# Skip term and output bias moved into the expert sum; norms, weight split, phases and wave sums redistributed over the engines

## The chip, the cores and the metric

One core of a Trainium2 chip. The metric is the device time of one launch in microseconds (us), lower is better. Engines: TensorE (PE), VectorE (DVE), ScalarE (ACT), GpSimd (POOL) and the DMA queues that SyncE (SP), ScalarE and GpSimd issue.

## What is computed

x is (16, 512, 128) float32, all arithmetic to float32 accuracy.

```python
xn = layernorm(x)                                  # over the last axis, no gain, eps 1e-5
# attention-like part, cumulative sums over the 512 steps of a batch
Bm, Cm = xn @ W_B + b_B, xn @ W_C + b_C            # (128, 128) weights
dt  = softplus((xn @ W_dt1 + b_dt1) @ W_dt2 + b_dt2)
phi = cumsum(omega * dt, axis=1)
mr  = cumsum(Bm * xn * cos(phi), axis=1)
mi  = cumsum(Bm * xn * sin(phi), axis=1)
attn = (Cm * (mr * cos(phi) + mi * sin(phi))) @ W_out + b_out + D * xn
# experts: 8 of them, 128 -> 512 -> 128, the top 2 of a token by softmax gate
p = top-2 of softmax(xn @ Wg + bg), renormalised
ffn = sum_e p[e] * (gelu(xn @ W1[e] + b1[e]) @ W2[e] + b2[e])
out = x + attn + ffn
```

## The kernel before

The state axis lies on the partitions, a batch of 512 steps is one tile of 128x512 (16 of them). Each engine runs one hand-written queue in order; semaphores tie the queues together.

**Front.** x comes in four loads into `acc`. VectorE computes mean and variance (`moments`) and writes normalised rows to `row` (`norm`, L689, one instruction per 128x128 tile, four a batch); GpSimd takes the inverse root (L288). TensorE waits for all constants, sets up (L361 to L365), then per batch transposes (`turn`, L372) and multiplies by the gate weights (`logits`, L377); ScalarE copies the transposed batch to `xnT` (L546). SyncE sends x to `out` (L251), so that everything else is added to it there by DMA.

**Gate and dispatch.** VectorE finds the top two and the class (pair of experts) of each token (L729 to L750); TensorE counts classes (L397, L401); a scan (L770) gives each token its place (`pos`, L781). ScalarE sums squares of the weights (L552, for power-of-two scales) and takes the gate's exp (L558). GpSimd then sends the 64 tiles of `row` to `sorted_rows` in device memory by 64 indirect DMAs (L328). Between them it adds D * xn to `out`, 16 DMAs (`add_skipped`, L321) of what VectorE computed (`skipped`, L847), and ahead of them b_out by one DMA (L315).

**Weights.** ScalarE scales each quarter (L568) and rounds it to float16 (L570); VectorE subtracts to get the low half (L862).

**Phases.** `z` (L408), ScalarE's softplus in four instructions (Abs L579, Relu L581, Exp L584, Ln L586) on two buffers, VectorE per batch: scan (`total`, L871), `turns` (L877), `whole` (L882), `phase` (L884).

**Waves.** Per batch b, in queue order. ScalarE: `waves(b)` (sine L599, Abs L600, cosine L602), `keep_result(b-1)` (L612, waits for the output matmuls, and for all of the skip DMAs), `high`. VectorE, `recall(b)`: p1, p2 (L903, L904), scans m1, m2 (L907, L909), a copy of zeros to `mixed` (L910), q1, q2 (L912, L914), `write(b+1)` (L896), qs (L919), and last the returned value (L922). TensorE: `write_read(b)` (L448, L449), `project(b-1)` (b2 by gates L437, then W_out L441, which waits for the returned value). GpSimd adds the result to `out` (L342). `mixed`, the sum over experts in sorted order, starts as zeros.
From batch 9 on each batch also takes two groups of 512 sorted tokens: load (L264), `turn_group` (L455), `high` (L616), `low` (L928), `keep_goes`. The order ScalarE follows:

```python
for b in range(B + 1):
    if b < B:
        waves(b)
    if b > 0:
        keep_result(b - 1)
```

**Experts.** 27 single items and 64 items of two units; TensorE layers L474 to L476 and L490 to L492, ScalarE gelu (L638, L646), VectorE split and gated sum (L961, L964, L973), then GpSimd's 64 indirect adds of `mixed` to `out` (L350).

## Time and profile before

| | |
|---|---|
| median of three runs | 581.86 us (579.13 to 583.63) |
| the profiled execution | 580.56 us |
| its span | 578.5 us |
| VectorE, TensorE, ScalarE, GpSimd busy | 441.1, 397.2, 339.7, 237.6 us |
| mean granted TensorE clock | 0.834 of full speed |
| chain that ended last | PE 43%, POOL 19%, DVE 18%, issue 12% |

Durations and times below are of this one execution, from the start of its span. A row of the timeline is: start, duration, engine, line, operation, output<-inputs, shapes and count, and in brackets the idle time of the engine before it with what ended it. Durations overlap a little between neighbours, so the cost of an instruction in a full queue is the distance of two starts. PEld is the load of a weight tile, PE the matmul.

### The profile page before, as it was taken

What the parts mean: (1) busy time and instruction counts of PE and PEld (TensorE: products, weight loads), DVE (VectorE), ACT (ScalarE), POOL (GpSimd) and SP (SyncE); (2) the same over time, 40 slices, a digit from 0 to 9 for tenths busy, and PEclk for the clock granted to TensorE, in tenths of its full rate; (3) what the DMA queues carried; (4) which work ended last, traced back from release to release, by engine and by line L of the source; (5) the groups of instructions that cost most, each with busy time, mean ns of one, the idle gap of its engine ahead of it and who ended that gap; (6) DMA issues with size and microseconds to landing.
All of it is one profiled execution on the core that took longest, in us unless ns stands there. A gap on an engine that the chain in (4) does not pass through costs nothing.

```text
span 578.5 us, 11827 instructions
## 1 busy us (share of the span) xinstructions
PE 397.2 (69%) x3392; PEld 297.5 (51%) x3392; DVE 441.1 (76%) x892; ACT 339.7 (59%) x655; POOL 237.6 (41%) x240
## 2 busy tenths in 40 slices
PE   0196220267642158878875888889999999999990
PEld 0063000011230034445654666668999999999980
DVE  5893899799980099999996444447888888888880
ACT  0046219399700223344433766669999999999970
POOL 1640218888888501111101000000655565568884
PEclk9999555675776567887786799999999999999996
DMA  8890195154555542235443000000222322322322
GB/s 272 269 364 13 13 206 126 34 90 81 96 87 89 113 91 36 37 44 106 101 81 65 3 2 2 2 2 2 26 26 29 29 26 26 30 27 24 29 26 23
DMA packets 35306, 39.75 MB, mean 69 GB/s; under 512 B 4336, under 2 KB 21936, under 8 KB 35248
## 3 DMA queue, kind: packets, MB, share of 16 engines
q0 software_dynamic: 17936, 21.28, 26.1%
q1 hardware_dynamic: 15008, 17.14, 9.5%
q10 hardware_dynamic: 2304, 0.58, 0.5%
q8 instruction: 33, 0.54, 0.4%
q14 instruction: 25, 0.20, 0.1%
HBM read 13.53 MB, written 25.46 MB: 67 GB/s over the span
## 4 chain that ended last, share of the span: by engine, by line
PE 43%; POOL 19%; DVE 18%; issue 12%; DMA 3%; ACTq 2%; ACT 1%; POOLq 1%; DVEq 0%
POOL sorted_rows L328 12%; PE ps L474 7%; PE ps L491 6%; PE ps L476 6%; PE ps L490 6%; PE ps L475 6%; PE ps L492 5%; POOL out L350 4%; DMA bgate<-in_L_ffn_bg 3%; POOL out L321 3%; PE ps L377 3%; DVE planes L907 2%; DVE planes L909 2%; DVE planes L919 2%; PE ps L441 2%
## 5 line engine op out<-in xcount | busy, mean ns | idle before, releaser
L638 ACT ACTIVATE exln<-ps,b1T,scl 128x256 f32<-128x256 f32 (+1 forms) x364 | 164.2, 532 | 32.4 <-DVE acc L964 14.6
L350 POOL DMA_INDIRECT out<-shared,goes x64 | 110.8, 1731 | 148.8 <-DVE shared L973 135.1
L490 PE MATMUL ps<-w2h,acc 128*128 x620 | 113.3, 219 | 1.0 <-DVE shared L973 0.8
L491 PE MATMUL ps<-w2l,acc 128*128 x620 | 113.2, 219 | 0.1
L492 PE MATMUL ps<-w2h,acc 128*128 x620 | 113.3, 220 | 0.0
L964 DVE SCALAR_TENSOR_TENSOR acc<-exln,scl,acc 128x1024 f16<-128x1024 f32 (+1 forms) x91 | 102.5, 1127 | 10.1
L474 PE MATMUL ps<-row,w 128*128 128x256 f16 (+1 forms) x364 | 95.5, 262 | 15.7 <-issue 15.7
L476 PE MATMUL ps<-row,w 128*128 128x256 f16 (+1 forms) x364 | 95.7, 263 | 0.0
L475 PE MATMUL ps<-row,w 128*128 128x256 f16 (+1 forms) x364 | 95.1, 261 | 0.1
L328 POOL DMA_INDIRECT sorted_rows<-row,pos x64 | 77.0, 1203 | 32.6 <-issue 18.8
L961 DVE TENSOR_SCALAR acc<-exln,scl 128x512 f16<-128x512 f32 (+1 forms) x91 | 40.7, 448 | 55.2 <-ACT exln L638 55.2
L612 ACT COPY acc<-ps 128x512 f32<-128x512 f32 x16 | 9.3, 583 | 94.5 <-PE ps L441 54.1
L490 PEld LDWEIGHTS ps<-w2h,acc 128*128 128x128 f16 x620 | 60.8, 98 | 4.5 <-issue 1.2
L491 PEld LDWEIGHTS ps<-w2l,acc 128*128 128x128 f16 x620 | 60.7, 98 | 3.6 <-issue 0.3
L492 PEld LDWEIGHTS ps<-w2h,acc 128*128 128x128 f16 x620 | 60.7, 98 | 0.0
L646 ACT ACTIVATE acc<-exln,scl 128x512 f16<-128x512 f32 (+1 forms) x91 | 60.7, 667 | 0.0
L441 PE MATMUL ps<-wO,exln 128*128 128x128 f32 x128 | 35.5, 446 | 35.7 <-DVE exln L922 35.7
L342 POOL DMA_DIRECT2D out<-acc x16 | 13.7, 855 | 104.7 <-ACT acc L612 95.9
L441 PEld LDWEIGHTS ps<-wO,exln 128*128 128x128 f32 x128 | 31.1, 327 | 49.6 <-DVE exln L922 49.6
L408 PE MATMUL ps<-xnT,wdt 128*128 128x512 f32 x32 | 29.2, 1018 | 33.6 <-ACT rbuf L581 30.9
L973 DVE SCALAR_TENSOR_TENSOR shared<-ps,acc,shared 128x128 f32<-128x128 f32 (+1 forms) x155 | 48.0, 344 | 1.4 <-PE ps L492 1.2
L474 PEld LDWEIGHTS ps<-row,w 128*128 x364 | 35.6, 98 | 25.8 <-issue 20.8
(194 smaller groups left out, 689.7 us busy)
## 6 DMA issues: line engine op xcount, KB each, us to landing
out<-acc POOLq DMA_DIRECT2D x32, 256.0 KB, 4.1
acc<-sorted_rows SPq DMA_DIRECT2D x16, 274.0 KB, 3.2
acc<-in_L_attn_x SPq DMA_DIRECT2D x4, 1024.0 KB, 10.9
out<-acc SPq DMA_DIRECT2D x4, 1024.0 KB, 10.9
out<-bout POOLq DMA_DIRECT2D x1, 4096.0 KB, 25.0
shared<-in_L_ffn_W SPq DMA_DIRECT2D x1, 2048.0 KB, 24.8
sorted_rows<-row,pos POOLq DMA_INDIRECT x64, 2.8
out<-shared,goes POOLq DMA_INDIRECT x64
```

Of the source, the lines that this page charges most:

```text
L328: G.indirect_dma_start(sorted_rows, bass.IndirectOffsetOnAxis(ap=pos[:, t:t + 1].bitcast(U32), axis=0), row[:, t, :], None, bounds_check=T ...
L350: G.indirect_dma_start(out, bass.IndirectOffsetOnAxis(ap=goes[:, u:u + 1].bitcast(U32), axis=0), mixed[:, u * D:(u + 1) * D], None, bounds ...
L441: mm = M.matmul(ps[:, 6 + b % 2, j * D:(j + 1) * D], ret[:, b % 2, j:SEQ:TPB], wO[:], start=False, stop=(j == TPB - 1), skip_group_check=True)
L474: M.matmul(o, hi, high, start=True, stop=False, skip_group_check=True)
L475: M.matmul(o, hi, low, start=False, stop=False, skip_group_check=True)
L476: mm = M.matmul(o, lo, high, start=False, stop=True, skip_group_check=True)
L490: M.matmul(o, a, his[c], start=(c == 0), stop=False, skip_group_check=True)
L491: M.matmul(o, a, los[c], start=False, stop=False, skip_group_check=True)
L492: mm = M.matmul(o, b, his[c], start=False, stop=(c == CH - 1), skip_group_check=True)
L638: S.activation(gel[n % 2][:, c, 0:width], flat_ps[:, (2 + 2 * (n % 2)) * 512 + c * width:][:, 0:width], ACT.Gelu, bias=biases[c][:, bass.d ...
L646: S.activation(hh[n % HR][:, 0:2, 0:width], gel[n % 2][:, 0:2, 0:width], ACT.Copy, scale=scl[:, 3:4]).then_inc(hh_act, 1)
L964: V.scalar_tensor_tensor(out=b, in0=g, scalar=scl[:, 3:4], in1=a, op0=ALU.mult, op1=ALU.subtract).then_inc(hl_done, 1)
```

## The change

- b_out (now one row for each expert) is added to b2 on the chip, and `b2diag` is loaded from that sum: the gates of a token add up to one. The DMA of b_out (L315) goes.
- D * xn is no longer added to `out`: GpSimd writes it, in sorted order, as the first value of `mixed` (`start_mixed`). The 16 products (L847), 16 DMAs (L321) and the copies of zeros (L910) go; the dispatch has nothing in between.
- Norm: ScalarE takes two of the four tiles of a batch (Identity with scale and bias; `shift` is -mean * rstd). TensorE turns six batches ahead of the set-up, then makes two batches of logits for each turn until it has caught up. The weight loads wait for the constants.
- `z` and the softplus of the first five batches come ahead of the class counts; the others stay, between them `whole_turns` on ScalarE (which was L882 on VectorE).
- Weights: one ScalarE instruction instead of two, the scaling is repeated in VectorE's subtraction.
- Waves: the returned value of b-1 moves into `recall(b)`, behind the scan m1; TensorE does `write_read(b+1)` ahead of `project(b-1)`; from batch 5 on the sum qs is GpSimd's (`add_waves`). Groups start at batch 6 (`groups_at`), with three row buffers instead of four.

```diff
-XR = 4
+XR = 3
+EARLY = 5
+OWN_SUMS = 5
+ACT_TILES = 2
+SETUP_AT = 6
 HR = 3
...
+def groups_at(b):
+
+    if b < 6:
+        return []
+    return [b - 6] if b < 11 else [g for g in (2 * b - 17, 2 * b - 16) if g < N_GROUPS]
...
-        turns, whole = flat(pr[:]), flat(gw)
-        content, p1, m1 = flat(g1), flat(g2), flat(lg)
-        p2, m2 = turns, whole
-        q1, q2, qs = m1, m2, m1
+        content, p1 = flat(g1), flat(g2)
+        p2, m2 = flat(pr[:]), flat(gw)
...
+        m1 = [flat(lg), cut(freed, at, SEQ)]
+        before_xs = flat(acc[:])[:, 0:XR * QUAD * ROW]
+        turns = [before_xs[:, i * SEQ:(i + 1) * SEQ] for i in (0, 1)]
+        whole = [before_xs[:, 2 * SEQ:3 * SEQ], flat(gw)]
+        before_res = flat(acc[:])[:, XR * QUAD * ROW:XR * QUAD * ROW + 2 * EARLY * SEQ].rearrange(
+            "p (b v n) -> p b v n", v=2, n=SEQ)
+        rel = [before_res[:, b, 0] if b < EARLY else relz[:, b % 2, :] for b in range(B)]
+        soft = [before_res[:, b, 1] if b < EARLY else lnz[:, b % 2, :] for b in range(B)]
+        decay = [soft[b] if b < EARLY else ex[:, b % 2, :] for b in range(B)]
         mixed = shared
...
+            sp.wait_ge(consts_in, 16 * N_CONSTS)
...
+            sp.wait_ge(b2out_done, 1)
             for t in range(P // E):
-                sp.dma_start(b2diag[t * E:(t + 1) * E, t % TPB, :], b2).then_inc(b2_in, 16)
+                sp.dma_start(b2diag[t * E:(t + 1) * E, t % TPB, :], b2out[:]).then_inc(b2_in, 16)
 
 
             sp.wait_ge(dispatched, 16 * T)
-            sp.wait_ge(skip_added, 16 * B)
+            sp.wait_ge(x_out, 16 * LOADS)
+            sp.wait_ge(phase_done, B)
             for g in range(N_GROUPS):
                 need(sp, xt_done, g - XR + 1)
                 need(sp, goes_done, g - XR + 1)
+                need(sp, init_done, g - XR + 1)
                 sp.dma_start(xs[g % XR], sorted_rows[g * QUAD * P:(g + 1) * QUAD * P, :].rearrange(
                     "(u p) c -> p u c", p=P)).then_inc(xs_in[g % XR], 16)
...
-            pool.wait_ge(x_out, 16 * LOADS)
-            pool.wait_ge(consts_in, 16 * N_CONSTS)
-            G.dma_start(out_seq, bout[:].rearrange("p j d -> p (j d)")[:, None, :].to_broadcast([P, B, SEQ]),
-                        accum_op=ALU.add).then_inc(bias_added, 16)
-
-
-            def add_skipped(b):
-                pool.wait_ge(skip_done, b + 1)
-                G.dma_start(out_seq[:, b], skipped[:, b].rearrange("p j d -> p (j d)"), accum_op=ALU.add
-                            ).then_inc(skip_added, 16)
-
             pool.wait_ge(row_gates, 1)
             pool.wait_ge(pos_ready, 1)
             pool.wait_ge(xn_done, B)
+            pool.wait_ge(xn_act, B)
             for t in range(T):
                 G.indirect_dma_start(
                     sorted_rows, bass.IndirectOffsetOnAxis(ap=pos[:, t:t + 1].bitcast(U32), axis=0),
                     row[:, t, :], None, bounds_check=TOK - 1, oob_is_err=False).then_inc(dispatched, 16)
-                if t == 15:
-                    pool.wait_ge(bias_added, 16)
-                if t >= 16 and t % 3 == 0:
-                    add_skipped(t // 3 - 6)
-            for b in range((T - 1) // 3 - 5, B):
-                add_skipped(b)
-
-
-            pool.wait_ge(skip_added, 16 * B)
-            for b in range(B):
+
+
+            def add_waves(b):
+                pool.wait_ge(q1_done, b + 1)
+                pool.wait_ge(q2_done, b + 1)
+                G.tensor_tensor(m1[b % 2], m1[b % 2], q2, ALU.add).then_inc(qs_pool, 1)
+
+            def add_result(b):
                 pool.wait_ge(res_done, b + 1)
                 G.dma_start(out_seq[:, b], res[b % AR], accum_op=ALU.add).then_inc(result_added[b % AR], 16)
+
+            def start_mixed(g):
+                pool.wait_ge(xs_in[g % XR], 16 * (g // XR + 1))
+                pool.wait_ge(sin_done, g + 1)
+                pool.wait_ge(ab_done, g + 1)
+                G.tensor_tensor(mixed[:, g * QUAD * P:(g + 1) * QUAD * P].rearrange("p (u d) -> p u d", u=QUAD),
+                                xs[g % XR][:, :, 0:D], skip[:, None, :].to_broadcast([P, QUAD, D]), ALU.mult
+                                ).then_inc(init_done, 1)
+
+            pool.wait_ge(x_out, 16 * LOADS)
+            pool.wait_ge(consts_in, 16 * N_CONSTS)
+            for b in range(B + 1):
+                if OWN_SUMS <= b < B:
+                    add_waves(b)
+                for g in groups_at(b):
+                    start_mixed(g)
+                if b >= 2:
+                    add_result(b - 2)
+            add_result(B - 1)
 
 
...
+            pe.wait_ge(pool_const, 2)
+            for b in range(SETUP_AT):
+                turn(b)
...
+            done = 0
+            for b in range(SETUP_AT, B):
                 turn(b)
-                if b:
-                    logits(b - 1)
-            logits(B - 1)
+                for _ in range(2 if done + 1 < b else 1):
+                    logits(done)
+                    done += 1
+            for b in range(done, B):
+                logits(b)
...
+            for b in range(EARLY):
+                z(b)
+
+            pe.wait_ge(relz_done, EARLY)
+            pe.wait_ge(absz_done, EARLY)
             pe.wait_ge(class_done, 1)
...
-            z(0)
-            z(1)
+            z(EARLY)
+            z(EARLY + 1)
...
+            write_read(0)
             for b in range(B + 1):
-                if b < B:
-                    write_read(b)
+                if b + 1 < B:
+                    write_read(b + 1)
                 if b > 0:
                     project(b - 1)
-                if b > B // 2:
-                    turn_group(2 * (b - B // 2) - 2)
-                    turn_group(2 * (b - B // 2) - 1)
+                for g in groups_at(b):
...
+            def norm_part(b):
+                if b % SPL == 0:
+                    act.wait_ge(shift_done, b // SPL + 1)
+                for t in range((b + 1) * TPB - ACT_TILES, (b + 1) * TPB):
+                    i = S.activation(row[:, t, 0:D], acc[:, t, :], ACT.Identity, bias=shift[:, t:t + 1],
+                                     scale=rstd[:, t:t + 1])
+                i.then_inc(xn_act, 1)
+
+            def keep_turned(b):
                 act.wait_ge(turned, b + 1)
                 S.copy(xnT[:, b, :].rearrange("p (n j) -> p n j", j=TPB),
                        ps[:, b % 4, :].rearrange("p (j n) -> p n j", j=TPB)).then_inc(xnT_done, 1)
+
+            for b in range(B + 2):
+                if b < B:
+                    norm_part(b)
+                if b >= 2:
+                    keep_turned(b - 2)
+                if b == SETUP_AT + 1:
...
+            def softplus(b):
                 u = b % 2
                 act.wait_ge(z_done, b + 1)
                 need(act, exp_done, b - 1)
                 S.activation(absz[:, u, :], ps[:, u, :], ACT.Abs, bias=cols[:, 5:6]).then_inc(absz_done, 1)
-                need(act, sum_done, b - 1)
-                S.activation(relz[:, u, :], ps[:, u, :], ACT.Relu, bias=cols[:, 5:6]).then_inc(relz_done, 1)
+                need(act, sum_done, b - 1 if b >= EARLY + 2 else 0)
+                S.activation(rel[b], ps[:, u, :], ACT.Relu, bias=cols[:, 5:6]).then_inc(relz_done, 1)
                 act.wait_ge(absz_done, b + 1)
                 need(act, ln_done, b - 1)
-                S.activation(ex[:, u, :], absz[:, u, :], ACT.Exp, scale=-1.0).then_inc(exp_done, 1)
+                S.activation(decay[b], absz[:, u, :], ACT.Exp, scale=-1.0).then_inc(exp_done, 1)
                 act.wait_ge(exp_done, b + 1)
-                S.activation(lnz[:, u, :], ex[:, u, :], ACT.Ln, bias=1.0).then_inc(ln_done, 1)
-
-            act.wait_ge(p_turned, 1)
-            S.copy(pT[:].rearrange("p g n -> p (g n)"), ps[:, 5, :]).then_inc(pT_done, 1)
+                S.activation(soft[b], decay[b], ACT.Ln, bias=1.0).then_inc(ln_done, 1)
+
+            act.wait_ge(x_out, 16 * LOADS)
+            for b in range(EARLY):
+                if b == 2:
+                    act.wait_ge(gate_max, 1)
+                    S.activation(pr[:], lg, ACT.Exp).then_inc(gate_exp, 1)
+                softplus(b)
+
+
+            act.wait_ge(scales_done, 1)
+            for i in range(W_PARTS):
+                w, c = divmod(i, W_PARTS // 2)
+                part = slice(c * W_COLS, (c + 1) * W_COLS)
+                S.activation((w1h, w2h)[w][:, part], wst[:, w, part], ACT.Copy, scale=scl[:, w:w + 1]
+                             ).then_inc(w_high, 1)
+
+            def whole_turns(b):
+                act.wait_ge(t1, b + 1)
+                need(act, phase_done, b - 1)
+                S.activation(whole[b % 2], turns[b % 2], ACT.Identity, bias=cols[:, 8:9]).then_inc(whole_done, 1)
+
+            act.wait_ge(left_done, 1)
+            for b in range(EARLY, B + 1):
+                if b < B:
+                    softplus(b)
+                if b == EARLY + 1:
+                    act.wait_ge(p_turned, 1)
+                    S.copy(pT[:].rearrange("p g n -> p (g n)"), ps[:, 5, :]).then_inc(pT_done, 1)
+                for w in (range(EARLY - 2) if b == EARLY else [b - 3]):
+                    whole_turns(w)
+            whole_turns(B - 2)
+            whole_turns(B - 1)
...
 
             def keep_result(b):
                 act.wait_ge(out_done, b + 1)
-                act.wait_ge(skip_added, 16 * B)
                 need(act, result_added[b % AR], 16 * (b // AR))
                 S.copy(res[b % AR], ps[:, 6 + b % 2, :]).then_inc(res_done, 1)
 
...
+                if b % SPL == 0:
+                    dve.wait_ge(rstd_done, b // SPL + 1)
+                    ts = slice(b * TPB, (b + SPL) * TPB)
+                    V.scalar_tensor_tensor(out=shift[:, ts], in0=mean[:, ts], scalar=-1.0, in1=rstd[:, ts],
+                                           op0=ALU.mult, op1=ALU.mult).then_inc(shift_done, 1)
+                for t in range(b * TPB, (b + 1) * TPB - ACT_TILES):
                     i = V.tensor_scalar(row[:, t, 0:D], acc[:, t, :], mean[:, t:t + 1], rstd[:, t:t + 1],
...
-            dve.wait_ge(x_out, 16 * LOADS)
-            for b in range(B):
-                V.tensor_tensor(skipped[:, b], row[:, b * TPB:(b + 1) * TPB, 0:D],
-                                skip[:, None, :].to_broadcast([P, TPB, D]), ALU.mult).then_inc(skip_done, 1)
+            for i in range(W_PARTS):
+                w, c = divmod(i, W_PARTS // 2)
+                part = slice(c * W_COLS, (c + 1) * W_COLS)
+                hi, lo = ((w1h, w1l), (w2h, w2l))[w]
+                dve.wait_ge(w_high, i + 1)
+                V.scalar_tensor_tensor(out=lo[:, part], in0=wst[:, w, part], scalar=scl[:, w:w + 1], in1=hi[:, part],
...
-                V.tensor_tensor_scan(steps_sum[b % 2], relz[:, b % 2, :], lnz[:, b % 2, :], 0.0, ALU.add, ALU.add
+                V.tensor_tensor_scan(steps_sum[b % 2], rel[b], soft[b], 0.0, ALU.add, ALU.add
                                      ).then_inc(sum_done, 1)
 
+            def to_turns(b):
+                dve.wait_ge(sum_done, b + 1)
+                need(dve, whole_done, b - 1)
+                V.tensor_scalar(turns[b % 2], steps_sum[b % 2], w_turn, ROUND, ALU.mult, ALU.add).then_inc(t1, 1)
+
             def to_phase(b):
-                dve.wait_ge(sum_done, b + 1)
-                need(dve, t2, b)
-                V.tensor_scalar(turns, steps_sum[b % 2], w_turn, ROUND, ALU.mult, ALU.add).then_inc(t1, 1)
-                if b + 1 < B:
-                    total(b + 1)
-                dve.wait_ge(t1, b + 1)
-                need(dve, phase_done, b)
-                V.tensor_scalar(whole, turns, ROUND, None, ALU.subtract).then_inc(t2, 1)
-                dve.wait_ge(t2, b + 1)
-                V.scalar_tensor_tensor(out=phase[:, b, :], in0=steps_sum[b % 2], scalar=w_turn, in1=whole,
+                dve.wait_ge(whole_done, b + 1)
+                V.scalar_tensor_tensor(out=phase[:, b, :], in0=steps_sum[b % 2], scalar=w_turn, in1=whole[b % 2],
                                        op0=ALU.mult, op1=ALU.subtract).then_inc(phase_done, 1)
 
             dve.wait_ge(w_low, W_PARTS)
             dve.wait_ge(items_ready, 1)
-            total(0)
-            for b in range(B):
-                to_phase(b)
+            for b in range(B + 1):
+                if b < B:
+                    total(b)
+                if b > 0:
+                    to_phase(b - 1)
+                if b < B:
+                    to_turns(b)
...
-                need(dve, ret_done, b)
-                V.tensor_tensor_scan(m1, p1, zeros[:], 0.0, ALU.add, ALU.add).then_inc(m1_done, 1)
+                need(dve, ret_done, b - 1)
+                V.tensor_tensor_scan(m1[u], p1, zeros[:], 0.0, ALU.add, ALU.add).then_inc(m1_done, 1)
+                if b > 0:
+                    returned_value(b - 1)
                 dve.wait_ge(p2_done, b + 1)
                 V.tensor_tensor_scan(m2, p2, zeros[:], 0.0, ALU.add, ALU.add).then_inc(m2_done, 1)
-                V.tensor_copy(mixed[:, b * SEQ:(b + 1) * SEQ], zeros[:])
                 dve.wait_ge(m1_done, b + 1)
-                V.tensor_tensor(q1, m1, cs[:, u, :], ALU.mult).then_inc(q1_done, 1)
+                V.tensor_tensor(m1[u], m1[u], cs[:, u, :], ALU.mult).then_inc(q1_done, 1)
                 dve.wait_ge(m2_done, b + 1)
                 V.tensor_tensor(q2, m2, sn[:, u, :], ALU.mult).then_inc(q2_done, 1)
                 if b + 1 < B:
                     write(b + 1)
-                dve.wait_ge(q2_done, b + 1)
-                dve.wait_ge(q1_done, b + 1)
-                V.tensor_tensor(qs, q1, q2, ALU.add).then_inc(qs_done, 1)
-                dve.wait_ge(qs_done, b + 1)
+                if b < OWN_SUMS:
+                    dve.wait_ge(q1_done, b + 1)
+                    dve.wait_ge(q2_done, b + 1)
+                    V.tensor_tensor(m1[u], m1[u], q2, ALU.add).then_inc(qs_done, 1)
+
+            def returned_value(b):
+                u = b % 2
+                if b < OWN_SUMS:
+                    dve.wait_ge(qs_done, b + 1)
+                else:
+                    dve.wait_ge(qs_pool, b - OWN_SUMS + 1)
                 need(dve, out_done, b - 1)
-                V.scalar_tensor_tensor(out=ret[:, u, :], in0=ps[:, 4 + u, :], scalar=cols[:, 1:2], in1=qs,
+                V.scalar_tensor_tensor(out=ret[:, u, :], in0=ps[:, 4 + u, :], scalar=cols[:, 1:2], in1=m1[u],
                                        op0=ALU.add, op1=ALU.mult).then_inc(ret_done, 1)
 
...
```

## Rows read from the trace of the kernel before

**Rows 1.** Busy time by stretch: us, each engine's busy time (instructions), granted clock, DMA
```profile
201.00:258.00 57.00, 40.92 (x107) 23.28 (x106) 55.85 (x80) 20.16 (x36) 6.82 (x8) 0.75 0.36 56
...
315.00:560.00 245.00, 230.37 (x2897) 206.44 (x2898) 180.02 (x333) 212.63 (x454) 100.81 (x59) 0.98 0.19 19
```

**Rows 2.** Timeline of ScalarE, the start of the waves after the skip DMAs
```profile
198.57 0.58 ACT L612 COPY acc<-ps 128x512 f32<-128x512 f32 x1 [40.33 <-DMA out<-acc]
...
200.24 0.72 ACT L602 ACTIVATE exln<-rbuf,cols 128x512 f32<-128x512 f32 x1
```

**Rows 3.** Timeline of VectorE in the waves
```profile
201.06 0.69 DVE L903 TENSOR_TENSOR planes<-planes,exln 128x512 f32<-128x512 f32 x1 [29.06 <-ACT exln L602]
...
203.41 1.20 DVE L909 TENSOR_TENSOR_SCAN planes<-pr,zeros 128x512 f32<-128x512 f32 x1
...
207.42 0.75 DVE L922 SCALAR_TENSOR_TENSOR exln<-ps,cols,planes 128x512 f32<-128x512 f32 x1
...
315.22 0.11 DVE L953 MEMSET row<- 128x64 uint32 x1
```

**Rows 4.** Timeline of VectorE: the class scan, low halves, phases, first product
```profile
68.25 3.89 DVE L770 TENSOR_TENSOR_SCAN planes<-ps,exln 128x1792 f32<-128x1792 f32 x1 [1.19 <-PE ps L397]
...
105.63 4.49 DVE L862 TENSOR_TENSOR w<-shared,w 128x2048 f16<-128x2048 f32 x2
...
114.56 1.22 DVE L871 TENSOR_TENSOR_SCAN planes<-rbuf,exln 128x512 f32<-128x512 f32 x1
...
125.70 0.75 DVE L884 SCALAR_TENSOR_TENSOR shared<-planes,cols 128x512 f32<-128x512 f32 x1
...
126.76 1.22 DVE L871 TENSOR_TENSOR_SCAN planes<-rbuf,exln 128x512 f32<-128x512 f32 x1
...
157.88 0.69 DVE L903 TENSOR_TENSOR planes<-planes,exln 128x512 f32<-128x512 f32 x1
```

**Rows 5.** Timeline of SyncE's queue and of TensorE in the front
```profile
13.49 21.88 SPq L251 DMA_DIRECT2D out<-acc  x4
...
36.54 1.02 PE L377 MATMUL ps<-xnT,spread 128*128 128x512 f32 x2
...
37.40 0.60 PE L372 MATMUL ps<-ident,row 128*128 128x128 f32 x4
...
49.52 1.97 PE L377 MATMUL ps<-xnT,spread 128*128 128x512 f32 x4
```

**Rows 6.** Timeline of ScalarE: squares, a table load, softplus (relu, next Abs)
```profile
53.05 1.04 ACT L552 ACTIVATE w<-shared 128x1024 f16<-128x1024 f32 x1
...
100.22 1.28 ACT L573 ACT_TABLE_LOAD   x1
...
128.01 0.69 ACT L581 ACTIVATE rbuf<-ps,cols 128x512 f32<-128x512 f32 x1 [0.19 <-DVE planes L871]
...
129.79 0.67 ACT L579 ACTIVATE zbuf<-ps,cols 128x512 f32<-128x512 f32 x1
```

**Rows 7.** Timeline of GpSimd: a memset and two issues of the dispatch
```profile
36.45 0.65 POOL L298 MEMSET zeros<- 128x512 f32 x1
...
86.21 0.97 POOL L328 DMA_INDIRECT sorted_rows<-row,pos  x1 [0.30 <-issue]
...
97.81 1.50 POOL L328 DMA_INDIRECT sorted_rows<-row,pos  x1 [0.30 <-issue]
```

**Rows 8.** Timeline of TensorE in the waves
```profile
151.47 2.08 PE L448 MATMUL ps<-xnT,wB 128*128 128x512 f32 x2 [3.99 <-ACT pT L589]
...
154.98 1.02 PE L448 MATMUL ps<-xnT,wB 128*128 128x512 f32 x2
...
208.23 2.24 PE L441 MATMUL ps<-wO,exln 128*128 128x128 f32 x8 [6.94 <-DVE exln L922]
...
245.87 1.02 PE L448 MATMUL ps<-xnT,wB 128*128 128x512 f32 x2
...
247.68 1.12 PE L437 MATMUL ps<-b2diag,pTs 32*128 32x512 f32 x2
```

112 lines of the change are left out of this document (47 added, 65 removed).

## The prediction

> **What bounds the kernel now.** I read the table of stretches first, because the engines' busy shares mix stages with different limits. From 315 to 560 us TensorE is at granted clock 0.98 and nearly always busy: these are the expert items, which the change does not touch. In 201 to 258 it is VectorE that is full, 55.85 of 57 us, while TensorE stands at a mean granted clock of 0.75 [rows 1]. Then the waits: ScalarE's first result copy (L612) idles 40.33 us until the last skip DMA has landed [rows 2], and everything behind it on ScalarE's queue, above all waves(2), waits too; VectorE stalls 29.06 us for that cosine (L903) [rows 3]. So the path before is: front to 68.25, positions and scales, weight split, phases from 114.56, waves from 157.88 [rows 4], the 29 us hole, waves at about 7 us a batch to 315.22 [rows 3], experts.
>
> **Front.** TensorE turns no batch before the constants are in. The logits of a batch take 0.86 us (36.54 to 37.40), a turn and logits 1.30 (ten of them from 36.54 to 49.52), so a turn 0.43; the last logits end at 51.5 [rows 5]. With six turns ahead of the set-up, 10 turns and 16 logits remain: 10 x 0.43 + 16 x 0.86 = 18.1 instead of 16 x 1.30 = 20.8. The expert weights now load behind the constants, so the constants land sooner; how much, no row shows, but it is enough if they are there by 24.9, when turn(5) ends behind the halved norms (4.1 us of statistics and 2.1 of norms a load). Set-up then ends at 27.4, and the last logits at 27.4 + 18.1 + 0.2 = 45.7, 5.8 us earlier than before; with no gain from the constants 4.5.
> That gain is then spent. ScalarE now does 8 squares in a row (1.04 each [rows 6]), the table load (1.28 [rows 6]), five softplus of 2.35 and the gate's exp, and TensorE may only count classes when the fifth relu is done: 45.7 + 0.5 + 8.3 + 1.3 + 4 x 2.35 + 0.5 + 1.3 = 67.0. The classes are ready at 60.6. Queued behind that wait are the counting matmuls, and VectorE's scan needs them: it starts at 68.9, against 68.25 [rows 4]. Net +0.6; the wait is 6 us long and eats the gain. The early softplus also waits for the copy of x to the output, which sits on SP's queue behind the weights and so behind the constants: its last issue ended at 35.4 [rows 5] and moves by at most 8 us, to 43.4, which leaves 12 us to land before ScalarE asks at 55.8. Taken as nothing, up to 3 us if the load engines are fuller than that.
>
> **Weight split.** Of VectorE, the 16 skip products (0.6 each, 9.7 us) and the wait for the item matmul go; of ScalarE, half of its 8 passes over the weights. The low halves, 2 x 4.49 us [rows 4], now run straight behind the lists: 92.9 + 9.0 + 0.55 for the items = 102.45, where the phases started at 114.56 [rows 4]. -12.1 us.
>
> **Phases.** VectorE loses a 0.40 us pass a batch to ScalarE (whole_turns). But ScalarE's queue is in order: softplus(b), whole(b-3), softplus(b+1), and from b = 7 on softplus's relu waits for total(b-2), as relz has two buffers. On VectorE total(b-2) stands behind to_phase(b-4), which waits for whole(b-4), which ScalarE did just before softplus(b). That closes a loop of one turn per batch. Its length from rows: phase start to next total 1.06 (125.70 to 126.76), total to relu 1.25 (126.76 to 128.01), relu to the next ScalarE instruction 1.78 (128.01 to 129.79) [rows 4, 6], whole itself 0.62 + 0.1, as no row shows it: between the 0.40 of VectorE's pass and the 0.72 of a sine, nearest to a copy of this shape (0.58 [rows 2]). Sum 4.8 us, against 2.63 before. By stepping the two queues, whole(3) starts at 112.1; nine turns of 4.8 bring whole(12) at 155.4; whole(13) to whole(15) take 2.2 each; last phase at 163.2, sine table 1.28 behind whole(15), first product (L903) at 165.7. It was at 157.88 [rows 4]. The stage grows by 19.9 us and eats the 12.1.
>
> **The hole goes.** Nothing waits for skip DMAs any more: -29.1 us [rows 3]. The dispatch, without 16 issues in between, is 64 issues of 0.97 to 1.50 with 0.3 between [rows 7] from about 84.4 on: it ends between 166 and 200, and group 0 is wanted only at batch 6, near 232, so what it gains has no taker. The b_out DMA, b2diag's later source and the three row buffers cost nothing for the same reason: they lie beside ScalarE's and VectorE's work with tens of us to spare.
>
> **Waves.** VectorE's own work falls from 7.0 to 6.6 us a batch (no copy of zeros, no wait inside qs), to 6.0 from batch 5 on. But two orders changed together. returned_value(b-1) now stands in recall(b), behind the cosine of b; and TensorE does write_read(b+1) ahead of project(b-1). ScalarE's order did not change: keep_result(b-1), then waves(b+1). So ret(b-1) -> write_read(b+1) -> project(b-1) -> keep_result(b-1) -> waves(b+1) -> p1, p2, m1 of b+1 -> ret(b): again a closed loop, one batch a turn. Before, ret(b-1) came a whole recall earlier relative to p1(b+1), and the loop had slack. Its length:
> - ret start to TensorE's start 0.81 (207.42 to 208.23 [rows 3, 8]).
> - write_read: slow 3.51 (151.47 to 154.98), fast 1.81 (245.87 to 247.68) [rows 8]. Every burst of this stage starts slow: L441 at 208.23 takes 2.24 for eight passes, and in the burst from 151.47 the pair is slow to its end and the next is not. So 3.5 for it.
> - L437, 512 columns: 0.9 fast, 1.75 slow; L441: 2.0 slow, about 1.1 fast (by the ratio of the pair). Taken 1.0 and 1.1, as the clock has risen by then, and 0.24 to the end of the last.
> - keep_result start to cosine start 1.67 (198.57 to 200.24 [rows 2]), cosine start to p1 0.82 (to 201.06), p1 to the place of ret 2.35 (201.06 to 203.41 [rows 3]).
> Sum 0.8 + 5.84 + 1.67 + 0.82 + 2.35 = 11.5 us a batch. Between keep_result and the next waves stand the group copies too (0.58 each, 0.5 from start to start; the turns run beside the result copy): 0.5 for each of batches 6 to 10 and 1.0 for 11 to 14, 6.5 us.
> ret(0) starts at 165.7 + 5.9 + 2.35 = 174.0; ret(14) at 174.0 + 14 x 11.5 + 6.5 = 341.5; project(14), two groups, ret(15), project(15), the last group: 12.5, so 354.0. Before this point was 315.22 [rows 3]. The stage without the hole was 128.3 and becomes 188.3: +60.
> GpSimd's sums and first values: add_waves is a 128x512 float32 addition, which no row shows. A 128x512 memset takes 0.65 [rows 7], which is the lower end; the upper, 1.5, is an issue held up by VectorE's products (97.81 [rows 7]). I take 1.3, twice the memset. It begins when q2 ends, and VectorE wants it only with ret(b), over 6 us later, after p1 to m1: hidden, and so are the 16 start_mixed behind it. Cover gone (a beat of 6 us), each would stand in VectorE's way in part.
> The Trainium skill's page SBUF — State Buffer, section Who interferes with whom, states that a VectorE instruction with two SBUF inputs and a GpSimd instruction that reads SBUF lock each other out; the rows have this for the issues (0.97 alone, 1.50 beside L847 [rows 7]). By that rule 16 start_mixed of 1.3 would take up to 21 us from a VectorE that is full; in the loop above it stands idle just then, and the sum is the same. The page GPSIMD Engine Reference, section Performance versus the Vector engine, has 4.5 us for 2048 columns, which would make an addition here about 1.2 us, an estimate.
>
> **Experts** unchanged, from 315.22 to the end. **Sum:** -12.1 + 19.9 - 29.1 + 60 = +38.7. Span 578.5 -> 617.2, time 619.3; the profiled execution took 580.56, 2.06 more than its span, and is 1.3 below the median of 581.86. Predicted: 621.
>
> **Rivals.**
> 1. *TensorE stays slow.* It is idle about half of each 11.5 us batch instead of 1.2 of 7. Then the TensorE part is 3.51 + 1.75 + 2.03 + 0.24 = 7.5, the loop 13.2: 14 x 1.7 more and some 3 in the ends, 648. Against it: after idle times of 4 and 7 us the bursts before still became fast within themselves.
> 2. *TensorE is fast from the start of bursts.* TensorE part 4.0, loop 9.65: 14 x 1.85 less, 595. Nothing in the rows shows a burst of this stage that starts fast.
> 3. *The loop doesn't bind, faster.* If ScalarE has the cosines ahead of VectorE, VectorE's work sets the beat: 5 x 6.6 + 6.0 + 5 x 6.8 + 5 x 7.6 + 8 = 119, the experts start near 285: 552. With each start_mixed in VectorE's way 573, which is what the rule of the State Buffer page would make of it. It decides where ret to cosine takes under 3.6 us; the rows give some 9. For it: VectorE is the full engine now [rows 1] and a 29 us hole goes.
> 4. *Half the loop:* the phase loop as above, the wave stage half as much longer, +30 instead of +60, as when TensorE could do L437 and L441 ahead of write_read: 591.
>
> **Chances.** Forecast with its own bounds (loop 10.7 to 12.4, front -1 to +3 us): 609 to 637, 0.68. Rival 1: 0.12; rivals 2 and 4: 0.10; rival 3: 0.10. The range of 593 to 648 takes in all but rival 3 and the outer edges. About 1% is what this kernel's runs can tell (579.1 to 583.6 in three): faster by over 1% 0.09, within 0.02, slower 0.89.
>
> **What would show it.** Waits of L397's line for the relu of the early softplus, some 6 us; VectorE idle some 2 us a batch in the phases and ScalarE's relu released by the scan; in the waves VectorE idle 4 to 5 us a batch before p1, released by ScalarE's cosine, and ScalarE idle before the result copy, released by L441. The phases' first scan near 103, L903 first near 166, the experts' first matmul near 355. Wrong if VectorE's product after `write` never waits for the cosine, if the wave beat is under 8 us, or if the experts' stretch changes by more than 2 us.

## The result and the profile after

The kernel after takes 648.3 us (median of 4, 645.73 to 649.03), the kernel before 581.2 beside it (579.13 to 583.63): ratio 1.1145, 95% interval 1.109 to 1.1199. The profiled execution took 645.73 us with a span of 643.9, against 580.56 and 578.5.

Four marks in VectorE's timeline cut both executions at the same places: the class scan, the first scan of the phases, the first product of the waves, and the last of the four memsets behind the last group, where the experts' stretch starts. Of the kernel after:

```profile
71.50 3.89 DVE L841 TENSOR_TENSOR_SCAN planes<-ps,exln 128x1792 f32<-128x1792 f32 x1 [6.96 <-PE ps L442]
...
105.52 1.23 DVE L939 TENSOR_TENSOR_SCAN planes<-acc 128x512 f32<-128x512 f32 x1
...
168.84 0.69 DVE L972 TENSOR_TENSOR planes<-planes,exln 128x512 f32<-128x512 f32 x1 [1.75 <-ACT exln L669]
...
379.87 0.11 DVE L1031 MEMSET row<- 128x64 uint32 x1
```

With the marks of before [rows 3, 4]:

| mark or stretch | before | after | difference | predicted |
|---|---|---|---|---|
| class scan starts | 68.25 | 71.50 | +3.25 | +0.6 |
| phases start | 114.56 | 105.52 | -9.0 | -12.1 |
| phase stage | 43.3 | 63.3 | +20.0 | +19.9 |
| hole for the skip DMAs | 29.1 | none | -29.1 | -29.1 |
| waves without the hole | 128.3 | 211.0 | +82.7 | +60 |
| experts to the end | 263.3 | 264.0 | +0.7 | 0 |
| span | 578.5 | 643.9 | +65.4 | +38.7 |

The time is lost in the waves. Busy time by stretch of the kernel after (phases, two parts of the waves, experts), columns as in [rows 1]:

```profile
106.00:169.00 63.00, 20.54 (x24) 5.95 (x24) 36.58 (x50) 38.32 (x63) 51.41 (x39) 0.55 0.13 43
169.00:250.00 81.00, 43.14 (x76) 19.54 (x76) 45.23 (x62) 13.66 (x24) 26.94 (x23) 0.54 0.19 37
250.00:380.00 130.00, 75.59 (x205) 43.42 (x204) 73.72 (x122) 32.17 (x57) 37.96 (x36) 0.70 0.28 49
380.00:644.00 264.00, 234.60 (x2952) 209.71 (x2952) 183.59 (x337) 213.81 (x456) 126.83 (x64) 0.96 0.20 20
```

No engine is full: VectorE, which had 55.85 of 57 us [rows 1], now has 45 of 81. A stage in which nobody is full and everybody waits is one long chain through all of them. One turn of it, from the returned value of batch 3 to that of batch 4, in the timelines of VectorE, TensorE and ScalarE:

```profile
216.43 0.73 DVE L999 SCALAR_TENSOR_TENSOR exln<-ps,cols,acc 128x512 f32<-128x512 f32 x1
...
221.09 0.75 DVE L965 SCALAR_TENSOR_TENSOR planes<-ps,cols,xnT 128x512 f32<-128x512 f32 x1 [1.62 <-PE ps L488]
...
227.94 0.69 DVE L972 TENSOR_TENSOR planes<-planes,exln 128x512 f32<-128x512 f32 x1 [5.50 <-ACT exln L669]
...
230.29 0.72 DVE L999 SCALAR_TENSOR_TENSOR exln<-ps,cols,planes 128x512 f32<-128x512 f32 x1
```
```profile
217.30 2.04 PE L487 MATMUL ps<-xnT,wB 128*128 128x512 f32 x2 [5.74 <-DVE exln L999]
219.14 1.92 PE L488 MATMUL ps<-xnT,wC 128*128 128x512 f32 x2
220.98 2.07 PE L476 MATMUL ps<-b2diag,pTs 32*128 32x512 f32 x2
222.98 2.24 PE L480 MATMUL ps<-wO,exln 128*128 128x128 f32 x8
```
```profile
225.46 0.58 ACT L678 COPY acc<-ps 128x512 f32<-128x512 f32 x1
...
227.12 0.72 ACT L669 ACTIVATE exln<-rbuf,cols 128x512 f32<-128x512 f32 x1
```

Read it as a relay: L999 to TensorE 0.87, write and read (L487, L488) 3.68, L476 2.00, L480 to the result copy 2.48 (0.2 of it a copy of gates that every fourth batch has), copy to cosine 1.66, cosine to product 0.82, product to the next L999 2.35. The sum is 13.86, and 230.29 - 216.43 is 13.86: nothing else is in the loop. The first and the last L999 before the end, 177.09 and 368.2, lie 14 turns apart: 13.65 us a turn with the groups. The waits of the stage say the same from the side (us in total, times, longest):

```profile
ACT acc L678 <- PE ps L480: 131.3, 13, 14.1
...
PE ps L487 <- DVE exln L999: 99.7, 14, 24.1
...
DVE planes L972 <- ACT exln L669: 37.1, 15, 5.9
...
DVE row L1005 <- ACT row L682: 34.6, 11, 4.6
...
DVE planes L965 <- PE ps L488: 22.1, 14, 1.6
```

Each engine waits for the next one round the ring. The phases do so too, with a beat of 4.83 us: the relu (L619) waits for the scan, and VectorE's phase for the whole number (L644), which ScalarE does behind four softplus instructions.

```profile
118.14 0.69 ACT L619 ACTIVATE rbuf<-ps,cols 128x512 f32<-128x512 f32 x1 [1.77 <-DVE planes L939]
...
119.92 0.71 ACT L644 ACTIVATE acc<-acc,cols 128x512 f32<-128x512 f32 x1
...
122.97 0.69 ACT L619 ACTIVATE rbuf<-ps,cols 128x512 f32<-128x512 f32 x1 [1.78 <-DVE planes L939]
```
```profile
120.66 0.75 DVE L949 SCALAR_TENSOR_TENSOR shared<-planes,cols,acc 128x512 f32<-128x512 f32 x1 [2.55 <-ACT acc L644]
```

### The profile page after: what moved, and what is told of

It reads as the page before. It is cut to its first block, busy times and chain, and to the rows that moved or that the text cites. A ratio compares the mean times of both kernels' runs of the same rounds, so it can differ in the third digit from the quotient of the medians.

```text
span 643.9 us, 11810 instructions
## 1 busy us (share of the span) xinstructions
PE 420.0 (65%) x3392; PEld 301.1 (47%) x3392; DVE 412.2 (64%) x807; ACT 353.5 (55%) x699; POOL 276.5 (43%) x250
## 4 chain that ended last, share of the span: by engine, by line
PE 52%; issue 10%; DVE 10%; ACT 9%; POOL 1%; POOLq 0%; DVEq 0%; ACTq 0%
PE ps L513 7%; PE ps L530 6%; PE ps L515 6%; PE ps L529 6%; PE ps L514 6%; PE ps L480 5%; PE ps L531 5%; PE ps L487 4%; PE ps L488 4%; PE ps L476 3%; DVE planes L939 3%; ACT exln L669 2%; DVE exln L999 2%; DVE acc L976 1%; DVE planes L976 1%
## 5 line engine op out<-in xcount | busy, mean ns | idle before, releaser
L382 POOL DMA_INDIRECT out<-shared,goes x64 | 126.8, 1982 | 132.6 <-DVE shared L1051 112.8
L1042 DVE SCALAR_TENSOR_TENSOR acc<-exln,scl,acc 128x1024 f16<-128x1024 f32 (+1 forms) x91 | 102.6, 1127 | 11.5 <-ACT acc L711 0.9
L343 POOL DMA_INDIRECT sorted_rows<-row,pos x64 | 86.4, 1350 | 41.8 <-DVE row L857 22.6
L487 PE MATMUL ps<-xnT,wB 128*128 128x512 f32 x32 | 31.2, 1078 | 99.7 <-DVE exln L999 99.7
L487 PEld LDWEIGHTS ps<-xnT,wB 128*128 128x128 f32 x32 | 8.1, 305 | 105.2 <-issue 105.2
L480 PEld LDWEIGHTS ps<-wO,exln 128*128 128x128 f32 x128 | 31.1, 327 | 22.9 <-issue 15.2
```

The lines of the kernel that those rows point to most:

```text
L343: G.indirect_dma_start(sorted_rows, bass.IndirectOffsetOnAxis(ap=pos[:, t:t + 1].bitcast(U32), axis=0), row[:, t, :], None, bounds_check=T ...
L382: G.indirect_dma_start(out, bass.IndirectOffsetOnAxis(ap=goes[:, u:u + 1].bitcast(U32), axis=0), mixed[:, u * D:(u + 1) * D], None, bounds ...
L480: mm = M.matmul(ps[:, 6 + b % 2, j * D:(j + 1) * D], ret[:, b % 2, j:SEQ:TPB], wO[:], start=False, stop=(j == TPB - 1), skip_group_check=True)
L487: M.matmul(ps[:, 2 + b % 2, :], wB[:], xnT[:, b, :], start=True, stop=True)
L1042: V.scalar_tensor_tensor(out=b, in0=g, scalar=scl[:, 3:4], in1=a, op0=ALU.mult, op1=ALU.subtract).then_inc(hl_done, 1)
```

## The experiments

The theory: the loss is two closed loops through in-order queues, and opening each at any one place gives its stage back. The rivals: TensorE at its lower clock, GpSimd beside VectorE, or the work moved to ScalarE. The stages of all runs, from the same marks, but the waves here only to the first of the four memsets, 0.24 us earlier:

| run | phases | waves | span | median (range) | ratio to before, 95% |
|---|---|---|---|---|---|
| before | 43.3 | 157.1 | 578.5 | see above | |
| after | 63.3 | 210.8 | 643.9 | 648.3 | 1.109 to 1.1199 |
| 1 waves ahead | 63.3 | 176.7 | 611.5 | 611.66 (610.0 to 613.32) | 1.049 to 1.0563 |
| 2 project first | 63.3 | 164.4 | 598.1 | 600.44 (599.89 to 601.0) | 1.0313 to 1.0354 |
| 3 returned last | 63.3 | 152.0 | 585.1 | 587.07 (583.62 to 587.71) | 1.0059 to 1.0119 |
| 4 all sums on VectorE | 63.3 | 223.3 | 656.7 | 659.3 (657.87 to 660.85) | 1.1324 to 1.1379 |
| 5 both orders back | 63.3 | 137.7 | 571.2 | 573.41 (572.8 to 574.07) | 0.9848 to 0.9905 |
| 6 rounding earlier | 46.4 | 211.7 | 628.9 | 630.87 (630.06 to 631.13) | 1.0831 to 1.0892 |
| 7 waves, groups ahead | 63.3 | 137.5 | 572.4 | 573.71 (572.09 to 574.23) | 0.9839 to 0.99 |
| 8 all loops open | 46.4 | 142.6 | 561.8 | 563.61 (562.84 to 564.03) | 0.9676 to 0.973 |
| 9 first sum primed | 46.4 | 133.4 | 554.1 | 555.38 (552.54 to 556.03) | 0.9499 to 0.9563 |
| 10 late groups, own 8 | 46.4 | 134.4 | 556.2 | 557.28 (554.52 to 558.01) | 0.9533 to 0.9594 |
| 11 late groups, own 16 | 46.4 | 139.4 | 561.7 | 563.25 (562.6 to 564.3) | 0.966 to 0.9705 |
| 12 six results | 46.4 | 125.8 | 544.1 | 546.25 (545.94 to 551.56) | 0.9367 to 0.9483 |

**1. ScalarE's link cut: waves(b+1) ahead of keep_result(b-1).**

```diff
-            for b in range(B + 1):
-                if b < B:
-                    waves(b)
+            waves(0)
+            for b in range(B + 1):
+                if b + 1 < B:
+                    waves(b + 1)
                 if b > 0:
                     keep_result(b - 1)
```


> Edit: in the changed kernel ScalarE alone is reordered: waves(b+1) goes ahead of keep_result(b-1), the copy of the gates behind keep_result. No work is added or removed. Theory (closed loop of the returned value, TensorE, result copy, next waves): the loop opens, the next limit is write(b+1) behind write_read(b+1), some 8.3 us a batch instead of 13.3, so the wave stage falls from 211.5 to about 140 us and the time from 648 to 570 to 590, VectorE's wait for the cosine gone. Rival (the stage is long because TensorE runs at its low clock, the work being the same): under 15 us saved, 633 or more. Rival (GpSimd's sums and first values hold VectorE): nothing changes, 645 to 650.

The loop opened: without groups a batch takes 8.3 us (L977 at 184.50, 192.77, 201.03) and no product but the first waits for a cosine. The wave stage is 34 us shorter than in the kernel after at the same mean granted clock, 0.64 in both, so these 34 us are not the clock's. But the time came out 22 us over the range. From batch 6 the beat is 11.7 to 14.1 us, and the low half of a group (L1010) waits for its high half (L684):

```profile
226.10 0.69 DVE L1010 TENSOR_TENSOR row<-ps,row 128x512 f16<-128x512 f32 x1 [2.52 <-ACT row L684]
...
239.35 0.69 DVE L1010 TENSOR_TENSOR row<-ps,row 128x512 f16<-128x512 f32 x1 [4.60 <-ACT row L684]
```

ScalarE makes the high half behind keep_result(b-1), and VectorE's next products stand behind the low half: a second loop, hidden by the first. My expectation had costed the groups as work, not as a link.

**2. TensorE's order back:** `write_read(b)` ahead of `project(b - 1)` as in before, nothing else.

> Edit: in the changed kernel TensorE alone is reordered, project(b-1) ahead of write_read(b+1) again. Theory: the 3.7 us of write_read leave the loop through the result copy, but write(b+1) now waits for L480 and write_read one after the other, some 10.3 us a batch: about 606 (600 to 615). Rival low clock: under 10 us saved. Rival GpSimd: 645 to 650.

Met, at the lower end of the range. The result copy no longer stands behind write and read, but these now stand behind L480, which waits for the returned value, and VectorE's write (L964) waits 47.0 us for them in 14.

**3. VectorE's order back:** `returned_value(b)` at the end of `recall(b)`, and with it every sum on VectorE, `OWN_SUMS = 16`.

> Edit: in the changed kernel the returned value of a batch is again the last step of its own recall, and all sums are VectorE's; TensorE and ScalarE keep the changed order. Theory: p1 of the next batch no longer stands between cosine and returned value, the loop goes round once in two batches, (10.8 + 6.6) / 2 = 8.7 us a batch: about 584 (575 to 595). Rival low clock: under 15 us saved. Rival GpSimd: the sums are away but 16 first values are left, so part of the loss returns, 620 to 640, the same as with the sums alone moved.

Met: with this order 61 of the 67 us are gone, and 72 against run 4, which has the same sums in the changed order (runs 2 and 3 overlap: each cuts the same ring). Of what is left over before, 24 us in the waves, 16.7 us are waits for a cosine (7 times, up to 3.9), and run 5 takes 15 of them away.

**4. Where the sums are done: `OWN_SUMS = 16` alone.**

> Edit: OWN_SUMS = 16 in the changed kernel, so GpSimd does no add_waves. Theory: GpSimd's sums are hidden behind the loop and VectorE has idle time for its own: 646 to 650, no change. Rival GpSimd (an addition there keeps VectorE from its SBUF inputs, or stands in the way of the returned value): at least 11 x 0.6, so 641 or less.

No change was expected; it is 11 us slower. GpSimd's first values of the mixture had been paced by its sum and ran where VectorE was idle. Without the sum they run when the rows arrive, and fall on VectorE's links of the loop. VectorE and GpSimd of this run:

```profile
312.68 2.20 DVE L976 TENSOR_TENSOR_SCAN acc<-planes,zeros 128x512 f32<-128x512 f32 x1
```
```profile
312.13 1.67 POOL L361 TENSOR_TENSOR shared<-acc,skip 128x512 f32<-128x512 f32 x1 [1.88 <-DMA acc<-sorted_rows]
```

The scan takes 1.22 elsewhere. L972, L973 and L976 together take 9.5 us more than in the kernel after, of the 12.5 by which the stage grew. So the port rivalry that the prediction called free was free only by its place in the loop.

**5. Both orders back** (runs 2 and 3 together).

> TensorE and VectorE both in their order of before within a batch (write and read of batch b ahead of the projection of b-1; returned value of b at the end of recall b; every sum of waves on VectorE). Theory (the loop through both queues made the stage long; what is left of it in the run with the returned value last, 24 us over before, is the projection queued behind the next batch's write and read, 3.9 us of wait for a cosine in every second batch): that wait goes, the wave stage is 128 to 136 us, and the time 562 to 572 us: 581 less 9.0 (front) plus 20.0 (phases) less 29.1 (hole) plus 0 to 8. Rival (what is left are GpSimd's 16 first values of the mixture beside VectorE's products and sums, and the groups taken three batches earlier): the stage stays at 145 to 152 us, 580 to 587 us.

The waits for the cosine are gone but for the first, 1.7 us, and VectorE is full, 134.8 of the 138 us from 170, as in the kernel before. The stage is 137.7, 2 us over the range (the time 1.4) and far from the rival's, 9.7 above the 128 of before. Stretched instructions of VectorE beside GpSimd's account for most of them:

```profile
L977 DVE TENSOR_TENSOR_SCAN planes<-pr,zeros 128x512 f32<-128x512 f32 x16 | 24.0, 1502 | 0.0
...
L979 DVE TENSOR_TENSOR acc<-acc,exln 128x512 f32<-128x512 f32 x8 | 10.2, 1274 | 0.0
...
L979 DVE TENSOR_TENSOR planes<-planes,exln 128x512 f32<-128x512 f32 x8 | 9.2, 1155 | 0.0
```

Undisturbed these take 1.21 and 0.67, so 4.7 and 8.7 us are lost, and 1.6 more in the products L972, a little under 1 us for each of the 16 first values. Less the 0.4 us a batch by which VectorE's own work is shorter than before, that is 8.6 of the 9.7. So the change without its two orders is a small win, 1.2% (interval 0.95 to 1.5): the 29 us hole and 8 of the front, less 20 in the phases and 10 here.

**6. The phase loop alone:**

```diff
-                for w in (range(EARLY - 2) if b == EARLY else [b - 3]):
+                for w in (range(EARLY - 1) if b == EARLY else [b - 2]):
                     whole_turns(w)
```


> Kernel after with one change: ScalarE rounds the turns of batch b-2 behind the softplus of batch b, where it took b-3, so that VectorE's rounded value is not queued behind one more softplus. Theory (a closed loop of 4.8 us a batch: four softplus instructions, the rounding, the phase, the next sum, which needs the phase's buffer): the loop opens, a batch costs 3.5 us (ScalarE's five instructions at 0.70), the phase stage falls from 63.3 to 43 to 47 us, the time by 16 to 20 us, to 628 to 633. Rival (ScalarE's and TensorE's turn through the two PSUM banks sets the beat, not the place of the rounding): 4.8 us a batch stays, 646 to 650 us.

Met in stage and time: 46.4 us, -17.4 us of time. The beat is 2.94 (VectorE's scans at 120.09, 123.04, 125.98) and not 3.5, as ScalarE's five instructions start 0.59 us apart and not 0.70; nine turns of 1.9 less are the 17 us. The wave stage moves by under 1 us. So 17 of the 20 us were the place of one ScalarE instruction in its queue, not its length.

**7. The group loop cut too:** run 1, with `turn_group` ahead of `project(b - 1)` on TensorE and `high(g)` ahead of `keep_result(b - 1)` on ScalarE.

> The run with sine and cosine of batch b+1 ahead of the kept result of b-1 (611.7 us), with one more change: in batch b TensorE turns the groups, and ScalarE keeps their high half, ahead of the projection and the kept result of b-1. Theory (from batch 6 a second loop closes through the groups: returned value, projection, kept result, high half, low half, and VectorE's next products behind it, 13.2 us a batch against 8.3 without groups): VectorE's wait for the high half (37.5 us in 16) goes, batches 6 to 15 take 8.5 to 10 us, and the time is 570 to 582 us. Rival (TensorE at its lower clock or the rows of the groups from DRAM hold the low half back): the wait stays or moves, 600 to 612 us.

Met: VectorE's wait for high halves falls from 37.5 to 0.4 us, the time by 38. Neither the change's order of VectorE nor its sums had to be undone, and with all the work where the change put it the stage is 137.5 us: what was moved to ScalarE and GpSimd did not cost the 67 us. Left are 15.8 us in which VectorE's write waits for TensorE's L488.

**8. All loops open:** run 7, run 6, and TensorE's write product ahead of `project` with a semaphore of its own, so that the write waits no more for a returned value.

```diff
-                if b + 1 < B:
-                    write_read(b + 1)
+                if b + 1 < B:
+                    write_in(b + 1)
                 for g in groups_at(b):
                     turn_group(g)
                 if b > 0:
                     project(b - 1)
+                if b + 1 < B:
+                    read(b + 1)
```


> All three orders at once: waves and groups ahead as in the run before this one, the write product of TensorE ahead of the projection with a semaphore of its own and the read product behind it, so that VectorE's write waits for no returned value, and the rounding one batch earlier; sums of waves on GpSimd from batch 5 as in after. Theory (each stage then goes at the pace of its busiest engine: waves VectorE's 6.0 to 6.7 us and 1.4 a group, phases ScalarE's 3.5): wave stage 115 to 125 us, phase stage 43 to 47, 535 to 548 us, some 40 below before. Rival (GpSimd's instructions beside VectorE's, or TensorE's 7 us a batch at the lower clock, take the place of the loop): wave stage 135 to 150 us, 555 to 575 us.

The beat is 6.56 us, VectorE's own work, as expected, and yet the time is 16 over the range and in the rival's, though for neither of its reasons: the stage is now early enough to run into GpSimd, which still issues the dispatch until 197.9. VectorE waits 18.06 us for the first sum (L352), and 9.33 of them have no releaser at all:

```profile
211.36 0.75 DVE L1010 SCALAR_TENSOR_TENSOR exln<-ps,cols,acc 128x512 f32<-128x512 f32 x1 [18.06 <-POOL acc L352]
```
```profile
197.91 2.84 POOL L356 DMA_DIRECT2D out<-acc  x3
210.08 1.25 POOL L352 TENSOR_TENSOR acc<-acc,planes 128x512 f32<-128x512 f32 x1 [9.33 <-issue]
```

**9. What the 9.3 us are:** one line between the reductions over partitions and the dispatch.

```diff
+            G.tensor_tensor(warm[:], minus_half[:, 0:1], minus_half[:, 1:2], ALU.add)
             pool.wait_ge(row_gates, 1)
```


> The run with all loops open (563.6 us) with one tiny GpSimd TENSOR_TENSOR (128x1) added between its two reductions over partitions and the dispatch. In that run the first sum of waves on GpSimd began 9.3 us after the last issue ahead of it, with nothing in the profile to wait for, while VectorE stood 18.1 us for it; the first arithmetic on GpSimd behind the dispatch came 7.5 to 9.3 us late in three runs. Theory (GpSimd loads the code of that operation anew because the reductions over partitions took its place; the tiny one pays for it where GpSimd waits for the positions anyway): the 9.3 us go, 553 to 557 us. Rival (it is the dispatch and the accumulating issues themselves behind which GpSimd has to load or to drain): the gap stays, 562 to 565 us.

Met: the time falls by 8.2 us, and the gap has moved to the tiny instruction, where GpSimd had nothing else to do; the first sum now starts with no gap behind the last issues. VectorE still waits 8.8 us for this sum, as it stands behind the dispatch. GpSimd of this run:

```profile
64.79 0.44 POOL L337 PARTITION_ALL_REDUCE b1max<-b1m  x1
72.02 0.18 POOL L340 TENSOR_TENSOR warm<-minus_half 128x1 f32<-128x1 f32 x1 [6.79 <-issue]
...
200.08 2.33 POOL L354 TENSOR_TENSOR acc<-acc,planes 128x512 f32<-128x512 f32 x1
```

So the dispatch is not the cause. That the reductions displaced the code is not shown: GpSimd's earlier TENSOR_TENSOR, the inverse roots, take a power and not a sum, and no run has the tiny instruction ahead of the reductions.

The Trainium skill's page GPSIMD Engine Reference, section Instruction dispatch, says that the first call to a freshly loaded kernel pays a load of some 6 us, with no instruction to see in the profile; the gap is 6.79 here, and 7.2 to 9.3 behind the dispatch in runs 3, 4, 5, 8 and 11.

**10 and 11. Past the dispatch:** groups from batch 8 on, and `OWN_SUMS` 8 or 16.

> The run with all loops open, with the groups from batch 8 on instead of 6 and VectorE's own sums up to batch 7, GpSimd's from batch 8. Theory (the 18 us in which VectorE stood in batch 5 were the dispatch that GpSimd still issued plus its first sum; by batch 8 both are over and the rows of the first groups have landed): no wait over 1 us in VectorE's row of returned values, wave stage 142.6 less 18 = 124 to 127 us, time 544 to 549 us. Rival (the groups, now two in each of seven batches, bind TensorE or ScalarE, or the later start of VectorE's last low half shows at the end): 550 to 558 us.

> As the run before this one, but every sum of waves on VectorE; GpSimd keeps the first values of the mixture only. Theory (with the loops open VectorE binds: eight sums at 0.6 us move to it, +5 us, and its products no longer stand behind GpSimd's sum, 0.3 us a batch, -2; but the first values now fall beside its products anyway): 0 to +5 us against the run before, 546 to 552 us. Rival (GpSimd's first values, with nothing to pace them, fall on VectorE's two-input products in every group, 0.8 us each, as where all sums went to VectorE in the kernel after: 659.3 against 648.3): +8 to +14, 555 to 562 us.

Run 10: the wait for the sum is gone, but the rival's range holds, for a reason that neither named. GpSimd adds no result to the output while it dispatches, there are four result buffers, and ScalarE's copy (L685), with the waves behind it, waits for a free one:

```profile
204.70 0.59 ACT L685 COPY acc<-ps 128x512 f32<-128x512 f32 x1 [18.27 <-DMA out<-acc]
```
```profile
207.19 0.69 DVE L982 TENSOR_TENSOR planes<-planes,exln 128x512 f32<-128x512 f32 x1 [8.88 <-ACT exln L674]
```

Run 11 against run 10: +6.0 us, between the two expectations (the 563.25 us itself is over both, as run 10 was). Eight sums on VectorE are 4.8 us of it, and its products beside the unpaced first values are stretched as in run 5 (the cosine products to 1.01 and 1.14 from 0.67).

**12. Six result buffers:** run 10 with `AR = 6`, the two more where the experts' hidden values come later, and the priming of run 9.

> The run with late groups and eight sums of VectorE's own (557.3 us), with six result buffers for four (the two more lie where the experts' hidden values come later) and the tiny GpSimd instruction ahead of the dispatch. In that run VectorE waited 8.9 us for a cosine in batch 7. Theory (GpSimd adds no result to the output before its 64 dispatch issues end at 200 us, so with four buffers ScalarE's fifth kept result waits for it, and sine and cosine are queued behind that): with six buffers the seventh result comes after 200 us anyway, the wait falls to 0 to 2 us, the stage to 125 to 128 us, 547 to 551 us. Rival (the dispatch is then late in another way: the rows of the first groups, which TensorE turns ahead of the projection, or the first sum of GpSimd): a wait of 5 to 9 us stands in batches 7 to 9 instead, 553 to 558 us.

546.25 us, 0.75 under the theory's range: no wait is left in the waves over 1.8 us, and VectorE is busy 124.05 of 126 us:

```profile
152.00:278.00 126.00, 96.46 (x271) 54.23 (x270) 124.05 (x183) 45.41 (x81) 84.87 (x63) 0.78 0.38 79
```

This beats both kernels: 5.75% under before (interval 5.2 to 6.3), 102 us under after. It keeps every part of the change and alters orders, the batch at which the groups begin, two counts, one semaphore with the waits that go with it, and one priming instruction.

## Why the prediction came out as it did

The direction and both loops were right, the size was not: 648.3 us lies outside the forecast's own bounds of 609 to 637 and at the upper edge of the wide range. Of the signs of being wrong none came: products wait for the cosine (4.3 to 5.9 us in turns without groups, 4 to 5 predicted), the beat is 13.65, the experts moved by 0.7.

**Front.** Turns ahead of the set-up and logits two at a time ran as stepped, but the set-up ended at 28.4 (predicted 27.4) and the first logits behind it at the lower clock, four in 2.93 us where they take 1.88 later; the last ended at 48.3, not 45.7. ScalarE's new norm tiles, 0.44 each, lie between its copies, a load that I had not stepped. The wait for the fifth relu is there (6.96 us of VectorE, released by L442), and all of the gain was spent as said; the scan came 2.6 late.

**Weight split.** -9.0 for -12.1: the 2.6 us of the front went through, and the low halves take 4.61 for 4.49. The mechanism and its own size stand.

**Phases.** Right in mechanism, place and size: 4.83 for 4.8 us a turn, 63.3 for 63.25 in all; run 6 opened the loop by one position in a queue.

**The hole.** Gone, and with no taker for the earlier dispatch, as said. That stopped being true once the loops were open: in runs 8 and 10 the dispatch is what the waves run into.

**Waves.** The loop is the one predicted, link by link; its size was 11.5, and the rows have 13.86 in the turn shown. The failing step is the term for L441 (L480 after): "about 1.1 fast (by the ratio of the pair)". There is no such value. In the first turn L476 runs at 1.12, and L480 right behind it still takes 2.13; across the stage its eight passes lie between 2.13 and 2.24:

```profile
181.63 1.12 PE L476 MATMUL ps<-b2diag,pTs 32*128 32x512 f32 x2
182.68 2.13 PE L480 MATMUL ps<-wO,exln 128*128 128x128 f32 x8
```

The kernel before had shown it in one of its other bursts. TensorE of before, with the fast L448 of 245.87 [rows 8] right behind, and the line's shortest, median and longest weight load and pass in ns:

```profile
243.90 2.13 PE L441 MATMUL ps<-wO,exln 128*128 128x128 f32 x8 [1.39 <-DVE exln L922]
```
```profile
L441 PEld LDWEIGHTS ps<-wO,exln x128: 307/330/332, 165.0 to 311.4; 128*128 128x128 f32 x128
L441 PE MATMUL ps<-wO,exln x128: 397/438/603, 165.0 to 311.5; 128*128 128x128 f32 x128
```

Eight passes of 128 columns, each with a float32 weight load of 0.3 us, start some 0.25 us apart whether their neighbours are fast or slow. That the load sets this pace is read from its length, not tried. L480 to the result copy was 1.1 + 0.24 = 1.34 in the sum and takes 2.17 to 2.48: 12.8 of the 23.6 us by which 14 turns were longer than mine (191.1 for 167.5). The Trainium skill's page TensorE: Matmul & The Clock Gate, section Weight-path perf modes — Fast Weight Load (FWL) and DoubleRow, says that the fast weight load is off for float32; the loads here fit that, 0.33 us for float32 and 0.10 for the experts' float16 ones (98 ns), but no run shows that this mode alone makes the difference.

The rest is rival 1 in part. The links of the 14 turns, from start to start:

| link | predicted | mean | more in 14 turns |
|---|---|---|---|
| returned value to TensorE | 0.81 | 0.87 | 0.9 |
| write and read | 3.5 | 3.64 | 2.0 |
| L476, a pair | 1.0 | 1.53 | 7.4 |
| L480 to the result copy | 1.34 | 2.25 | 12.8 |
| copy to cosine, groups included | 1.67 and 6.5 in all | 2.20 | 0.9 |
| cosine to product to returned value | 3.17 | 3.17 | 0.0 |

But for rounding they add up to the 23.6. From L476 to L480 it is 1.05 us in four turns, 2.00 in five and between the two in the other five. The granted clock is 0.54 in 169 to 250, close to the lower of the levels 1.2 and 2.4 GHz, and 0.70 in 250 to 380. "After idle times of 4 and 7 us the bursts before still became fast within themselves" held for some turns only: in the one shown above, after 5.74 us idle, L487, L488 and L476 are slow to the end. So that the time of rival 1, 648, was met is luck: it was made by a mixture, a term that is 2.13 even where its neighbour is fast, and a clock that rose in some turns only.

**GpSimd.** The 128x512 addition takes 1.25 us (I took 1.3) and was hidden, as said. "Cover gone, each would stand in VectorE's way in part": runs 4, 5 and 11 show it, just under 1 us each. That is the rule of the Trainium skill's page SBUF — State Buffer, section Who interferes with whom. The upper bound by it was 21 us; run 5 has 15.0.

**Experts.** +0.7, within the 2 us allowed.
